# Value bias, value store and last normalisation of a cross-attention stage handed to other engines, first turn of its maxima one head later

## The chip, the cores and the metric

One core of a Trainium2 chip runs the whole program. The metric is the device time of one execution in microseconds, the median of several runs.

## The reference, cut to what matters

The program is two decoder layers of six blocks. The change acts in the second block, a cross-attention over 16 items of 128 channels and 256 positions with 16 heads of 8 channels:

```python
q = jnp.einsum('oc,bct->bot', Wq, target) + bq[None, :, None]
k = jnp.einsum('oc,bcs->bos', Wk, source) + bk[None, :, None]
v = jnp.einsum('oc,bcs->bos', Wv, source) + bv[None, :, None]
...
dot = jnp.einsum('bhdt,bhds->bhts', q, k) / math.sqrt(HEAD_DIM)
mask = target_mask[:, :, :, None] * source_mask[:, :, None, :]
dot = mask * dot - (1.0 - mask) * NEG
amap = jax.nn.softmax(dot, axis=-1) * mask
out = jnp.einsum('bhts,bhds->bhdt', amap, v)
...
x = _layernorm(x + out, axis=-1)
```

## The kernel before

The cross-attention is a software pipeline over the 16 items: each step `u` runs 16 heads `n`, and in one head TensorE makes the scores of item `u+1` for their maxima (stage B) and the scores of item `u` again for the exponentials (stage C). VectorE takes the maxima, ScalarE the exponentials. GpSimd splits eight heads' maxima into three bf16 parts; TensorE transposes the parts ("turns" them: half 0 behind head 11, half 1 behind head 2 of the next step), ScalarE copies them out one head later, and a DMA puts them into the rows of the stack that stage C reads from head 0 (half 0) and head 8 (half 1). Around this lie the projections of item `u+3` (head 0), with their copy on ScalarE (head 1) and their masking and splitting on GpSimd, the values of item `u+2` (head 3) with a bias add on VectorE and a masked store on GpSimd, and the residual and normalisation of item `u-2`. GpSimd's order in a step is fixed: the residual of `u-2`, the splitting of the projections, the root for the normalisation, the split of maxima half 0, the value store, the split of maxima half 1.

Of the kernel before, what the change touches and what calls it, by code (L numbers as in the profile page):

```python
# [17 lines left out]
BF16 = mybir.dt.bfloat16  # L18
ALU = mybir.AluOpType
# [3 lines left out]
P = 128  # L23
# [37 lines left out]
PROJECT = (0,0,3,3)  # L61
TURN0, TURN1 = 11, 2

# [129 lines left out]
def self_attention_0(nc, signals, ins, sb_, need_alone, psum, x_res, ident, identb, half, w_qk, w_v, w_o,  # L193
# [6 lines left out]
    with ExitStack() as ctx:  # L200
# [80 lines left out]
        with nc.Block() as block:  # L281
            @block.sync
            def _(sp):
# [54 lines left out]
                for u in range(-3, NPAIR):  # L338
                    if u == 0:
                        cross.store_rows(sp)  # L340
                    step(u, stages_of(u))
                for u in range(-3, NB):
# [133 lines left out]
            def _(act):  # L476
# [46 lines left out]
                for u in range(-3, NPAIR):  # L523
                    step(u, stages_of(u))
                for u in range(-1, NB + 1):
                    cross_step(u)
# [104 lines left out]
            def _(pool):  # L631
# [59 lines left out]
                for u in range(-3, NPAIR):  # L691
                    step(u, stages_of(u))
                cross_step(-3)
                cross_step(-2)
# [5 lines left out]
class CrossConstants:  # L700
# [5 lines left out]
    def __init__(self, ctx, nc, ins, sb_):  # L706
        def sb(name, shape, dt=F32):
            return sb_("a1_" + name, shape, dt, ctx)

        self.bass, self.inputs = nc, ins  # L710
        self.w_q, self.w_k, self.w_v = sb("w_q", [P, P]), sb("w_k", [P, P]), sb("w_v", [P, P])
        self.biases = sb("biases", [P, 2])
        self.b_q = sb("b_q", [P, 1])
        self.b_v = sb("b_v", [P, P])
        self.upper = sb("upper", [P, 2])
        self.mask_row = sb("mask_row", [P, NB, T1])
        self.mask_col = sb("mask_col", [P, NB, KC])
        self.v_pad = sb("v_pad", [P, 3, KC, H1, 32])
        self.mask_b = sb("mask_b", [NB, T1])
        self.kinds = sb("mask_src", [NB, PARTS, T1])  # L720
        self.left = sb("mask_left", [NB, PARTS, T1])
        self.parts = sb("mask_parts", [NB, PARTS, PARTS, T1], BF16)
        self.rows = sb("mask_rows", [NB, 16, 2, T1], BF16)
        self.scratch = nc.dram_tensor("mask_scratch", [NB, 2, 2, 8, 2 * T1], BF16).ap()
        self.loads = 7 * 16
        names = ("a1_mask_loaded", "a1_loaded", "a1_prepared", "a1_cleared", "a1_mask_saved")
        self.mask_loaded, self.loaded, self.prepared, self.cleared, self.rows_stored = (ctx.enter_context(nc.semaphore(n)) for n in names)
# [5 lines left out]
    def fetch(self, sp):  # L733
        loads = ((self.w_q[:], self.inputs["l0x_q"]), (self.w_k[:], self.inputs["l0x_k"]), (self.w_v[:], self.inputs["l0x_v"]),
                 (self.mask_row[:], self.inputs["mask"].unsqueeze(0).broadcast_to([P, NB, T1])),
                 (self.b_v[:], self.inputs["l0x_bv"].broadcast_to([P, P])), (self.mask_col[:], self.inputs["mask_col"]),
                 (self.upper[:], self.inputs["upper"]))
        for dst, src in loads:
            sp.dma_start(dst, src).then_inc(self.loaded, 16)
        assert self.loads == 16 * len(loads)  # L740

    def store_rows(self, sp):

        sp.wait_ge(self.prepared, PREPARED)
        for e in range(2):
            sp.dma_start(self.scratch[:, :, e], self.rows[:].rearrange("b (x m) s t -> b x m (s t)", x=2)) \
                .then_inc(self.rows_stored, 16)

    def clear(self, pool):
        pads = self.v_pad[:].rearrange("p s c (k q) w -> p (s c) k q w", k=QUADS)  # L750
        self.bass.gpsimd.memset(self.v_pad[:], 0.0).then_inc(self.cleared, 1)
        pool.wait_ge(self.cleared, 1)
        for n in range(QUADS):
            at = (n * DH1 + 16) % 32
            self.bass.gpsimd.memset(pads[:, :, n, :, at:at + DH1], 1.0).then_inc(self.cleared, 1)
# [32 lines left out]
def cross_attention_0(ctx, nc, signals, ins, sb_, need_alone, psum, x_res, identb, half, cross, before):  # L788
# [9 lines left out]

    w_q, w_k, w_v, b_q, b_v, biases = cross.w_q, cross.w_k, cross.w_v, cross.b_q, cross.b_v, cross.biases
    upper, mask_row, mask_col, v_pad, scratch = cross.upper, cross.mask_row, cross.mask_col, cross.v_pad, cross.scratch  # L800
# [7 lines left out]
    probs = before.stack[:].rearrange("p s t -> p (s t)")[:, probs_at:probs_at + 16 * BANK].bitcast(F32).rearrange("p (n t) -> p n t", n=8)  # L808
    v_tmp = sb("v_tmp", [P, KC, P])
    neg_max = sb("neg_max", [P, 2, 2, 2, 4])  # L810
# [8 lines left out]
    mean_var = sb("mean_var", [P, 2])  # L819
    var_eps = sb("var_eps", [P, 1])  # L820
    rstd = sb("rstd", [P, 1])
    src_loaded = [Signal(ctx.enter_context(nc.semaphore(f"a1_src_loaded{s}")), 0, 16) for s in range(3)]
# [7 lines left out]
    v_done = signal("v_done", 1)  # L830
    v_added = signal("v_added", 1)
    padded = signal("padded", 4)
    max_scores = signal("max_scores", H1)
# [15 lines left out]
    moments = signal("moments", 1)  # L849
    eps_added = signal("eps_added", 1)  # L850
    rooted = signal("rooted", 1)
    done = signal("done", 1)
# [55 lines left out]
    def tensor(pe):  # L908

        def step(u):  # L910
# [16 lines left out]
            def project_values(kc):  # L927
                if kc == 0:
                    if a == 0:
                        need(pe, before.max_copied, NPAIR - 1, 2)  # L930
                    if a in (1, 2):
                        need(pe, before.added, NPAIR - 1, a)
                    need(pe, summed, u - 2, 2)
                mm = pe.matmul(psum[:, turn_bank, kc * P:(kc + 1) * P], source[:, a % 3, kc * P:(kc + 1) * P],
                               w_v[:], start=True, stop=True)
                if kc == KC - 1:
                    mm.then_inc(v_done.sem, 1)

            def weigh(w, k, kc):

                if kc == 0:
                    need(pe, exps, w, 4 * k + 4)
                    if k == 0:
                        need(pe, padded, w, 4)
                        need(pe, max_copied, w, 2)
                for qd in range(4):
                    mm = pe.matmul(psum[32 * qd:32 * qd + 32, PV[w % 3], k // 2 * T1:(k // 2 + 1) * T1],  # L947
                                   v_pad[:, w % 3, kc, 4 * k + qd],
                                   probs[:, (4 * k + qd) % 8, kc * T1:(kc + 1) * T1],
# [4 lines left out]
            def turn_max(w, j):  # L954
                need_alone(pe, max_split, w, 4 * (j + 1))
                if j == 0 and "A" in stages:
                    need_alone(pe, v_added, a, 1)
                if j:
# [44 lines left out]
    def scalar(act):  # L1003

        def step(u):
            stages = stages_of(u)
            p, b, d = u + 3, u + 1, u + -1
            def copy_max(w, j):
# [5 lines left out]
            for n in range(H1):  # L1014
                if "P" in stages and n == PROJECT[1] + 1:
                    if p == 0:
# [6 lines left out]
                    nc.scalar.activation(qk[:, 1], psum[:, QKB, T1:2 * T1], ACT.Identity, bias=biases[:, 1:2]) \  # L1023
                        .then_inc(qk_copied.sem, 1)
                if "D" in stages and n == 4:

                    need(act, weighted, d, QUADS)
# [16 lines left out]
    def vector(dve):  # L1044
        def step(u):
            stages = stages_of(u)
            a, b, d, e = u + 2, u + 1, u + -1, u + -2
            for n in range(H1):
# [3 lines left out]
                if "E" in stages and n == 5:  # L1052
                    need_alone(dve, stated, e, 1)
                    nc.vector.bn_aggr(mean_var[:], stats[:]).then_inc(moments.sem, 1)
                if "E" in stages and n == 10:
                    need(dve, rooted, e, 1)
                    nc.vector.tensor_scalar(x_res[:, e], y[:], mean_var[:, 0:1], rstd[:],
                                            ALU.subtract, ALU.mult).then_inc(done.sem, 1)
                if "D" in stages and n in (6, 7):
# [9 lines left out]
                if "D" in stages and n in (9, 11, 13, 15):  # L1069
# [3 lines left out]
                    nc.vector.reciprocal(r_den[:, part], r_den[:, part]).then_inc(inverted.sem, 1)  # L1073
                if "A" in stages and n == PROJECT[3] + 2:
                    need(dve, v_done, a, 1)
                    need(dve, padded, a - 1, 4)
                    nc.vector.tensor_tensor(v_tmp[:], psum[:, PV[b % 3], 0:D].rearrange("p (c o) -> p c o", c=KC),
                                            b_v[:].unsqueeze(1).broadcast_to([P, KC, P]), ALU.add).then_inc(v_added.sem, 1)
                if "B" in stages:
# [9 lines left out]
    def gpsimd(pool):  # L1089
# [13 lines left out]
        def step(u):  # L1103
# [29 lines left out]
            if "E" in stages:  # L1133
                need_alone(pool, moments, e, 1)
                nc.gpsimd.tensor_scalar(var_eps[:], mean_var[:, 1:2], 1.0, LN_EPS, ALU.mult, ALU.add).then_inc(eps_added.sem, 1)
                need_alone(pool, eps_added, e, 1)
                nc.gpsimd.tensor_tensor(rstd[:], var_eps[:], half[:, 0:1], ALU.pow).then_inc(rooted.sem, 1)
            if "B" in stages:
                split_max(b, 0)
            if "A" in stages:  # L1140

                if a == 0:
                    pool.wait_ge(cross.cleared, 1 + QUADS)
                need_alone(pool, v_added, a, 1)
                need_alone(pool, weighted, u - 1, QUADS)
                col = mask_col[:, a].unsqueeze(2).unsqueeze(3).broadcast_to([P, KC, 4, DH1])
                for k in range(QUADS):
                    src = v_tmp[:].rearrange("p c (q k d) -> p c q k d", q=4, k=4)[:, :, :, k]
                    nc.gpsimd.tensor_tensor(v_pad[:, a % 3, :, 4 * k:4 * k + 4, DH1 * k:DH1 * (k + 1)], src, col, ALU.mult) \
                        .then_inc(padded.sem, 1)  # L1150
            if "B" in stages:
# [1322 lines left out]
```

## Time and profile before

| what | value |
| --- | --- |
| time, median of 3 runs | 1058.52 us (1056.98 to 1058.91) |
| the profiled execution | 1052.26 us, span 1050.5 us |
| granted TensorE clock over the span | 0.902 |
| busy, share of the span | PE 79%, PEld 54%, DVE 59%, ACT 42%, POOL 40% |
| 250 to 450 us: L973 waits of PE and PEld for the maxima L1084 | 12.3 and 46.5 us |
| 250 to 450 us: L962 (the turn) waits of PE for POOL's split L1101 | 12.0 us, 11 times |
| 250 to 450 us: L983 waits of PE and PEld for the DMA of the turned maxima | 5.0 and 9.0 us, 11 times each |
| 250 to 450 us: POOL's waits for the maxima L1084 | 41.1 us, 11 times |

PE is TensorE's matmuls, PEld its weight loads, DVE VectorE, ACT ScalarE and POOL GpSimd; L962 is line 962 of the kernel. The clock is a share of full speed. Idle time in brackets stands before an instruction, with what ended it. The shares are averages over six blocks; the change lies within the second of them, about 205 to 490 us.

### The profile page before, as it was taken

The page shows a single profiled execution, that of the slowest core. Times are in us where ns is not written, and L with a number is a line of the kernel's source. Part 1 is how long each engine was busy: PE and PEld are TensorE (multiplying, and loading weights), DVE is VectorE, ACT ScalarE, POOL GpSimd, SP SyncE. Part 2 cuts the span into 40 slices and gives each one's busy share as a digit, 9 for nine tenths or more (in the row PEclk, how much of TensorE's full clock was granted, in tenths as well). Part 3 has the DMA queues.
Part 4 walks back from the last instruction along what each step waited for, and adds up shares of the span by engine and source line. Part 5 has one row for each costly group of instructions (what it writes and reads, how often), then busy time and mean ns, then how long its engine had stood idle before and what let it go on. Part 6 is the DMA issues. An engine that isn't in the chain of part 4 may idle for free. (4 is left out here: it accounts for less than half of the span.)

```text
span 1050.5 us, 19209 instructions
## 1 busy us (share of the span) xinstructions
PE 830.6 (79%) x6562; PEld 568.6 (54%) x6563; DVE 623.2 (59%) x1315; ACT 440.1 (42%) x1004; POOL 416.0 (40%) x693
## 2 busy tenths in 40 slices
PE   3699989868878888876619599952877778999996
PEld 3466666523323333322206488842767666878885
DVE  6456776568787878886184111103676986555554
ACT  1133332317666666666313144422656644233221
POOL 4655443265656565633117300015667652010000
PEclk8699999959899888999759799985989898999999
DMA  3945733032222223210792333333211100000000
GB/s 103 217 81 114 189 71 63 28 94 75 68 74 77 72 68 84 63 49 2 253 366 106 105 120 120 120 120 103 71 36 56 31 1 1 1 21 1 21 22 20
DMA packets 90696, 86.27 MB, mean 82 GB/s; under 512 B 8713, under 2 KB 86497, under 8 KB 89905
## 3 DMA queue, kind: packets, MB, share of 16 engines
q1 hardware_dynamic: 87537, 76.77, 26.5%
q0 software_dynamic: 3072, 8.39, 2.5%
q8 instruction: 49, 0.80, 0.3%
q14 instruction: 38, 0.31, 0.1%
HBM read 39.98 MB, written 19.40 MB: 57 GB/s over the span
## 5 line engine op out<-in xcount | busy, mean ns | idle before, releaser
L1084 DVE TENSOR_REDUCE a_neg_max<-psum 128x2 f32<-128x512 f32 x256 | 165.8, 673 | 44.4 <-PE psum L973 43.5
L1036 ACT ACTIVATE stack<-psum 128x512 f32<-128x512 f32 x256 | 147.0, 596 | 67.5 <-PE psum L983 66.4
L973 PE MATMUL psum<-stack 64*128 64x256 bf16 x512 | 100.2, 294 | 22.1 <-DVE a_neg_max L1084 20.9
L1848 PE MATMUL psum<-by_token,a_w_parts 128*128 128x512 f32 x432 | 112.4, 409 | 0.0
L983 PE MATMUL psum<-stack 64*128 64x256 bf16 x512 | 99.3, 286 | 8.3 <-DMA stack<-a_max_rows 7.8
L1848 PEld LDWEIGHTS psum<-by_token,a_w_parts 128*128 128x128 f32 x432 | 82.5, 192 | 15.7
L947 PE MATMUL psum<-stack,a_v_pad 128*32 128x256 f32 x1024 | 86.4, 411 | 3.8 <-ACT a_max_rows L1011 1.7
L973 PEld LDWEIGHTS psum<-stack 64*128 64x128 bf16 x512 | 32.5, 98 | 98.2 <-DVE a_neg_max L1084 69.6
L578 DVE TENSOR_REDUCE neg_max<-psum 128x4 f32<-128x512 f32 x64 | 43.7, 685 | 50.2 <-PE psum L444 50.2
L1618 DVE COPY m_r_t<-psum 128x512 f32<-128x512 f32 x24 | 15.6, 686 | 86.0 <-PE psum L1529 86.0
L498 ACT ACTIVATE probs<-psum 128x512 f32<-128x512 f32 x64 | 38.6, 603 | 64.3 <-PE psum L423 64.3
L2068 ACT ACTIVATE a_xt<-psum 128x512 f32<-128x512 f32 x36 | 21.5, 598 | 103.5 <-PE psum L1848 103.5
L1869 PE MATMUL psum<-a_down_parts,a_result 128*128 128x256 f32 x432 | 57.9, 284 | 6.4 <-DVE a_result L2234 6.4
L1869 PEld LDWEIGHTS psum<-a_down_parts,a_result 128*128 128x128 f32 x432 | 56.0, 191 | 10.5 <-DVE a_result L2234 6.8
L1549 PE MATMUL psum<-m_w,m_a_t 128*128 x192 | 44.6, 385 | 4.6 <-ACT m_a_t L1585 4.6
L2384 POOL TENSOR_SCALAR a_y_var_eps<-a_y_mean_var 128x2 f32<-128x2 f32 x8 | 1.5, 192 | 116.5 <-DVE a_y_mean_var L2250 116.3
L2324 POOL COPY a_idx_cur<-idx 128x4 int32<-128x4 int32 x8 | 1.5, 187 | 113.3 <-POOLq L1415 113.3
L983 PEld LDWEIGHTS psum<-stack 64*128 64x128 bf16 x512 | 30.5, 96 | 22.1 <-DMA stack<-a_max_rows 13.5
L1549 PEld LDWEIGHTS psum<-m_w,m_a_t 128*128 128x128 f32 x192 | 35.5, 190 | 11.7 <-issue 7.4
L356 PE MATMUL psum<-xt,l_qk 128*128 128x256 f32 x128 | 36.8, 444 | 6.1 <-DMA sin<-in_sin 6.1
L2223 DVE TENSOR_TENSOR a_q_pad<-a_xt,psum 128x512 f32<-128x512 f32 x32 | 22.0, 687 | 31.1 <-PE psum L1848 27.3
L441 PE MATMUL psum<-mask_qk,identb 128*128 128x512 bf16 x64 | 25.6, 399 | 17.8 <-DMA stack<-parts 17.6
(293 smaller groups left out, 1944.5 us busy)
## 6 DMA issues: line engine op xcount, KB each, us to landing
stack<-parts SPq DMA_DIRECT2D x48, 256.0 KB, 5.0
stack<-parts SPq DMA_DIRECT2D x96, 128.0 KB, 2.6
expert_rows<-m_zeros SPq DMA_DIRECT2D x1, 6144.0 KB, 25.7
m_r_tok<-expert_rows SPq DMA_DIRECT2D x12, 512.0 KB, 4.3
expert_results<-m_y_tok SPq DMA_DIRECT2D x12, 512.0 KB, 3.2
stack<-mask_scratch SPq DMA_DIRECT2D x32, 128.0 KB, 2.7
m_w<-in_l0m_w SPq DMA_DIRECT2D x1, 4096.0 KB, 22.5
m_w<-in_l0m_w SPq DMA_DIRECT2D x1, 2816.0 KB, 12.0
```

The source lines that it names most:

```text
L356: mm = pe.matmul(psum[:, bank, c * PAIR:(c + 1) * PAIR], w_qk[:, kc, n * D + c * P:n * D + (c + 1) * P], xt[:, a % 4, kc], start=kc == 0, ...
L441: pe.matmul(psum[:, B[n % 2]], identb[:], mask_qk[:], start=True, stop=False, skip_group_check=True)
L498: nc.scalar.activation(probs[:, n % 4], psum[:, C[n % 2]], ACT.Exp, scale=DK0 ** -0.5) \
L578: nc.vector.tensor_reduce(neg_max[:, j, c, 4 * r:4 * r + 4], psum[:, B[n % 2]].rearrange("p (h t) -> p h t", t=P), AX.X, ALU.max, negate=T ...
L947: mm = pe.matmul(psum[32 * qd:32 * qd + 32, PV[w % 3], k // 2 * T1:(k // 2 + 1) * T1], v_pad[:, w % 3, kc, 4 * k + qd], probs[:, (4 * k + ...
L973: mm = pe.matmul(psum[:, B[n % 2], qc * T1:(qc + 1) * T1], head[:, 0, qc * P:(qc + 1) * P], head[:, 1], start=True, stop=True)
L983: mm = pe.matmul(psum[:, C[n % 2], kc * T1:(kc + 1) * T1], head[:, 1, kc * P:(kc + 1) * P], head[:, 0], start=True, stop=True)
L1036: nc.scalar.activation(probs[:, (n ^ 1) % 8], psum[:, C[n % 2]], ACT.Exp).then_inc(exps.sem, 1)
L1084: nc.vector.tensor_reduce(neg_max[:, j, :, n % 2, n % 8 // 2], psum[:, B[n % 2]].rearrange("p (c t) -> p c t", t=T1), AX.X, ALU.max, negat ...
L1549: mm = pe.matmul(psum[:, k, 0:D], a_t[:, k, c], w2[:, bass.ds(expert[k] * HC + c, 1)].squeeze(1), start=c == 0, stop=c == HC - 1)
L1848: mm = pe.matmul(psum[:, (GATE, UP)[n][i % 2]].rearrange("p (b t) -> p b t", t=P), w_parts[:, wp, n, kc, t * P:(t + 1) * P], ht_parts[:, 4 ...
L1869: mm = pe.matmul(psum[:, 6 + j // 2, j % 2 * D:(j % 2 + 1) * D], act_parts[:, i % 2, ap, j * P:(j + 1) * P], down_parts[:, wp, t], start=t ...
```

## The change

The bias of the values is split into three bf16 rows and added by a matmul of ones against them, into the bank that the value projection then accumulates into. The masked store of the values moves from GpSimd to ScalarE, two activations in head 5, and VectorE's bias add is gone. The last normalisation moves from VectorE (head 10) to ScalarE (head 9) as `rstd * y + shift`, with two more small operations on GpSimd. The turn of half 0 and its copy come one head later.

```diff
-TURN0, TURN1 = 11, 2
+TURN0, TURN1 = 12, 2
...
             def project_values(kc):
...
                     need(pe, summed, u - 2, 2)
+                    if a == 0:
+                        pe.wait_ge(cross.loaded, cross.loads + PARTS * 16)
+                    pe.matmul(psum[:, turn_bank, 0:KC * P], cross.bias_ones[:], cross.bias_parts[:], start=True, stop=False,
+                              skip_group_check=True)
                 mm = pe.matmul(psum[:, turn_bank, kc * P:(kc + 1) * P], source[:, a % 3, kc * P:(kc + 1) * P],
-                               w_v[:], start=True, stop=True)
+                               w_v[:], start=False, stop=True, skip_group_check=True)
...
                 if j == 0 and "A" in stages:
-                    need_alone(pe, v_added, a, 1)
+                    need_alone(pe, padded, a, KC)
...
+                if "A" in stages and n == PROJECT[3] + 2:
+                    if a == 0:
+                        act.wait_ge(cross.cleared, 1 + QUADS)
+                    need(act, v_done, a, 1)
+                    need(act, weighted, u - 1, QUADS)
+                    for kc in range(KC):
+                        nc.scalar.activation(cross.values(a % 3, kc),
+                                             psum[:, PV[b % 3], kc * P:(kc + 1) * P].rearrange("p (q k d) -> p k q d", q=4, k=4),
+                                             ACT.Copy, scale=mask_col[:, a, kc:kc + 1]).then_inc(padded.sem, 1)
+                if "E" in stages and n == 9:
+                    need(act, rooted, e, 2)
+                    nc.scalar.activation(x_res[:, e], y[:], ACT.Identity, scale=rstd[:], bias=shift[:]).then_inc(done.sem, 1)
...
-                if "E" in stages and n == 10:
-                    need(dve, rooted, e, 1)
-                    nc.vector.tensor_scalar(x_res[:, e], y[:], mean_var[:, 0:1], rstd[:],
-                                            ALU.subtract, ALU.mult).then_inc(done.sem, 1)
...
-                if "A" in stages and n == PROJECT[3] + 2:
-                    need(dve, v_done, a, 1)
-                    need(dve, padded, a - 1, 4)
-                    nc.vector.tensor_tensor(v_tmp[:], psum[:, PV[b % 3], 0:D].rearrange("p (c o) -> p c o", c=KC),
-                                            b_v[:].unsqueeze(1).broadcast_to([P, KC, P]), ALU.add).then_inc(v_added.sem, 1)
...
                 nc.gpsimd.tensor_scalar(var_eps[:], mean_var[:, 1:2], 1.0, LN_EPS, ALU.mult, ALU.add).then_inc(eps_added.sem, 1)
-                need_alone(pool, eps_added, e, 1)
+                nc.gpsimd.tensor_scalar(neg_mean[:], mean_var[:, 0:1], -1.0, 0.0, ALU.mult, ALU.add).then_inc(eps_added.sem, 1)
+                need_alone(pool, eps_added, e, 2)
                 nc.gpsimd.tensor_tensor(rstd[:], var_eps[:], half[:, 0:1], ALU.pow).then_inc(rooted.sem, 1)
+                need_alone(pool, rooted, e, 1)
+                nc.gpsimd.tensor_tensor(shift[:], neg_mean[:], rstd[:], ALU.mult).then_inc(rooted.sem, 1)
...
-                for k in range(QUADS):
-                    src = v_tmp[:].rearrange("p c (q k d) -> p c q k d", q=4, k=4)[:, :, :, k]
-                    nc.gpsimd.tensor_tensor(v_pad[:, a % 3, :, 4 * k:4 * k + 4, DH1 * k:DH1 * (k + 1)], src, col, ALU.mult) \
-                        .then_inc(padded.sem, 1)
```

The three rows of the bias are made once, by five small GpSimd operations and three DMAs in the first block.

## Rows read from the trace of the kernel before

**Rows 1.** Timeline of PE, 299 to 318 us: start, length, instruction, idle before it.

```profile
309.06 0.28 PE L973 MATMUL psum<-stack 64*128 64x256 bf16 x1
...
310.96 0.27 PE L962 MATMUL psum<-identb,a_max_parts 128*24 128x128 bf16 x2 [1.50 <-POOL a_max_parts L1101]
...
315.16 0.60 PE L983 MATMUL psum<-stack 64*128 64x256 bf16 x2 [0.23 <-DMA stack<-a_max_rows]
```

**Rows 2.** Timeline of POOL in the same step.

```profile
302.58 1.28 POOL L1119 TENSOR_TENSOR xt<-xt,a_mask_row 128x512 f32<-128x512 f32 x1
...
308.72 0.55 POOL L1137 TENSOR_TENSOR a_rstd<-a_var_eps,half 128x1 f32<-128x1 f32 x1 [0.18 <-POOL a_var_eps L1135]
```

**Rows 3.** Timeline of ACT in the same step.

```profile
300.98 0.47 ACT L1023 ACTIVATE xt<-psum,a_biases 128x256 f32<-128x256 f32 x1
...
307.59 0.60 ACT L1036 ACTIVATE stack<-psum 128x512 f32<-128x512 f32 x1 [0.35 <-PE psum L983]
...
312.12 0.35 ACT L1011 COPY a_max_rows<-psum 24x256 bf16<-24x256 bf16 x1
```

More of the change, by code:

```diff
@@ L340, in _ @@
                         cross.store_rows(sp)
+                    if u == 5:
+                        cross.spread_bias(sp)
                     step(u, stages_of(u))
@@ L524, in _ @@
                     step(u, stages_of(u))
-                for u in range(-1, NB + 1):
+                for u in range(-1, NB + 2):
                     cross_step(u)
@@ L692, in _ @@
                     step(u, stages_of(u))
+                    if u == 3:
+                        cross.split_bias(pool)
                 cross_step(-3)
@@ L713, in __init__ @@
         self.b_q = sb("b_q", [P, 1])
-        self.b_v = sb("b_v", [P, P])
         self.upper = sb("upper", [P, 2])
@@ L717, in __init__ @@
         self.mask_col = sb("mask_col", [P, NB, KC])
-        self.v_pad = sb("v_pad", [P, 3, KC, H1, 32])
+        self.v_pad = sb("v_pad", [P, 3, KC, QUADS * (P + DH1)])
+        self.bias_row = sb("bias_row", [1, P])
+        self.bias_left = sb("bias_left", [1, KC, P])
+        self.bias_rows = sb("bias_rows", [1, PARTS, KC, P], BF16)
+        self.bias_parts = sb("bias_parts", [PARTS, KC * P], BF16)
+        self.bias_ones = sb("bias_ones", [PARTS, P], BF16)
         self.mask_b = sb("mask_b", [NB, T1])
@@ L735, in fetch @@
                  (self.mask_row[:], self.inputs["mask"].unsqueeze(0).broadcast_to([P, NB, T1])),
-                 (self.b_v[:], self.inputs["l0x_bv"].broadcast_to([P, P])), (self.mask_col[:], self.inputs["mask_col"]),
+                 (self.bias_row[:], self.inputs["l0x_bv"]), (self.mask_col[:], self.inputs["mask_col"]),
                  (self.upper[:], self.inputs["upper"]))
@@ L747, in store_rows, with values, split_bias, spread_bias @@
                 .then_inc(self.rows_stored, 16)
+    def values(self, slot, kc):
+        return self.v_pad[:, slot, kc].rearrange("p (k w) -> p k w", k=QUADS)[:, :, 0:P].rearrange("p k (q x) -> p k q x", q=4)[:, :, :, 0:DH1]
+    def split_bias(self, pool):
+        pool.wait_ge(self.loaded, self.loads)
+        self.bass.gpsimd.memset(self.bias_ones[:], 1.0).then_inc(self.prepared, 1)
+        row = self.bias_row[:].unsqueeze(1).broadcast_to([1, KC, P])
+        rows = [self.bias_rows[:, n] for n in range(PARTS)]
+        self.bass.gpsimd.tensor_scalar(rows[0], row, 1.0, 0.0, ALU.mult, ALU.add).then_inc(self.prepared, 1)
+        pool.wait_ge(self.prepared, PREPARED + 2)
+        self.bass.gpsimd.tensor_tensor(self.bias_left[:], row, rows[0], ALU.subtract).then_inc(self.prepared, 1)
+        pool.wait_ge(self.prepared, PREPARED + 3)
+        self.bass.gpsimd.tensor_scalar(rows[1], self.bias_left[:], 1.0, 0.0, ALU.mult, ALU.add).then_inc(self.prepared, 1)
+        pool.wait_ge(self.prepared, PREPARED + 4)
+        self.bass.gpsimd.tensor_tensor(rows[2], self.bias_left[:], rows[1], ALU.subtract).then_inc(self.prepared, 1)
+    def spread_bias(self, sp):
+        sp.wait_ge(self.prepared, PREPARED + 5)
+        for n in range(PARTS):
+            sp.dma_start(self.bias_parts[n:n + 1], self.bias_rows[:, n].rearrange("o c t -> o (c t)")).then_inc(self.loaded, 16)
     def clear(self, pool):
-        pads = self.v_pad[:].rearrange("p s c (k q) w -> p (s c) k q w", k=QUADS)
+        pads = self.v_pad[:, :, :, 0:H1 * 32].rearrange("p s c (k q w) -> p (s c) k q w", k=QUADS, w=32)
         self.bass.gpsimd.memset(self.v_pad[:], 0.0).then_inc(self.cleared, 1)
@@ L797, in semaphore @@
         return ctx.enter_context(nc.semaphore("a1_" + name))
-    w_q, w_k, w_v, b_q, b_v, biases = cross.w_q, cross.w_k, cross.w_v, cross.b_q, cross.b_v, cross.biases
+    w_q, w_k, w_v, b_q, biases = cross.w_q, cross.w_k, cross.w_v, cross.b_q, cross.biases
     upper, mask_row, mask_col, v_pad, scratch = cross.upper, cross.mask_row, cross.mask_col, cross.v_pad, cross.scratch
@@ L808, in cross_attention_0 @@
     probs = before.stack[:].rearrange("p s t -> p (s t)")[:, probs_at:probs_at + 16 * BANK].bitcast(F32).rearrange("p (n t) -> p n t", n=8)
-    v_tmp = sb("v_tmp", [P, KC, P])
     neg_max = sb("neg_max", [P, 2, 2, 2, 4])
@@ L820, in cross_attention_0 @@
     var_eps = sb("var_eps", [P, 1])
+    neg_mean, shift = sb("neg_mean", [P, 1]), sb("shift", [P, 1])
     rstd = sb("rstd", [P, 1])
@@ L830, in cross_attention_0 @@
     v_done = signal("v_done", 1)
-    v_added = signal("v_added", 1)
-    padded = signal("padded", 4)
+    padded = signal("padded", KC)
     max_scores = signal("max_scores", H1)
@@ L849, in cross_attention_0 @@
     moments = signal("moments", 1)
-    eps_added = signal("eps_added", 1)
-    rooted = signal("rooted", 1)
+    eps_added = signal("eps_added", 2)
+    rooted = signal("rooted", 2)
     done = signal("done", 1)
@@ L943, in weigh @@
                     if k == 0:
-                        need(pe, padded, w, 4)
+                        need(pe, padded, w, KC)
                         need(pe, max_copied, w, 2)
@@ L947, in weigh @@
                     mm = pe.matmul(psum[32 * qd:32 * qd + 32, PV[w % 3], k // 2 * T1:(k // 2 + 1) * T1],
-                                   v_pad[:, w % 3, kc, 4 * k + qd],
+                                   v_pad[:, w % 3, kc, (4 * k + qd) * 32:(4 * k + qd + 1) * 32],
                                    probs[:, (4 * k + qd) % 8, kc * T1:(kc + 1) * T1],
@@ L1006, in step @@
             stages = stages_of(u)
-            p, b, d = u + 3, u + 1, u + -1
+            p, a, b, d, e = u + 3, u + 2, u + 1, u + -1, u + -2
             def copy_max(w, j):
@@ L1135, in step @@
                 nc.gpsimd.tensor_scalar(var_eps[:], mean_var[:, 1:2], 1.0, LN_EPS, ALU.mult, ALU.add).then_inc(eps_added.sem, 1)
-                need_alone(pool, eps_added, e, 1)
+                nc.gpsimd.tensor_scalar(neg_mean[:], mean_var[:, 0:1], -1.0, 0.0, ALU.mult, ALU.add).then_inc(eps_added.sem, 1)
+                need_alone(pool, eps_added, e, 2)
                 nc.gpsimd.tensor_tensor(rstd[:], var_eps[:], half[:, 0:1], ALU.pow).then_inc(rooted.sem, 1)
+                need_alone(pool, rooted, e, 1)
+                nc.gpsimd.tensor_tensor(shift[:], neg_mean[:], rstd[:], ALU.mult).then_inc(rooted.sem, 1)
             if "B" in stages:
                 split_max(b, 0)
[L1140 to L1146, printed above, removed]
-                for k in range(QUADS):
-                    src = v_tmp[:].rearrange("p c (q k d) -> p c q k d", q=4, k=4)[:, :, :, k]
-                    nc.gpsimd.tensor_tensor(v_pad[:, a % 3, :, 4 * k:4 * k + 4, DH1 * k:DH1 * (k + 1)], src, col, ALU.mult) \
-                        .then_inc(padded.sem, 1)
             if "B" in stages:
```

## The prediction

> A cross-attention step takes about 16.9 us, and GpSimd's fixed order sets it: TensorE waits 1.50 us at the turn of the maxima, 310.96 us, for a split that follows the root, which ends at 309.27 us [rows 1, 2]. Behind that the maxima's copy ends at 312.47 and their DMA releases the next step's head 0 at 315.16, 2.7 us later, already with a short wait [rows 1, 3].
>
> The change frees VectorE of two operations and GpSimd of the value store, but GpSimd does that store behind the split, in slack. Ahead of the split it gains two small operations, about 0.6 us by my estimate. The turn one head later hides this and most of the 1.50 us.
>
> The cost is on ScalarE. In head 9 it must now wait for root and shift, at about 309.85, while its exponential of that head started at 307.59 [rows 2, 3]. Exponentials 9 to 11 then run from about 310.3 to 312.1, the weighing in head 12 needs them, and turn, head 13 and the copy follow: the copy would end near 314.3 rather than 312.47, and head 0 come 1.8 us late. The next projection copies come late by as much. GpSimd begins their masking at 302.58, 1.13 us behind the copy's end at 301.45 [rows 2, 3]; so 0.7 us of the 1.8 reaches GpSimd in each step. VectorE's relief should give some 0.2 back: 0.5 us over 15 steps, 7.5 us.
>
> The strongest way to the other side: ScalarE catches up and the step stays bound by maxima, split and turn; a head of about 0.9 us leaves this loop against 0.6 us added, VectorE sheds 0.7 us, and at 0.5 us a step the kernel ends near 1051 us.
>
> I predict 1066 us, with a range of 1049 to 1077; faster 0.26, same 0.12, slower 0.62.

## The result, and the profile after

The changed kernel is slower, by about three times what was forecast.

| what | before | after |
| --- | --- | --- |
| time, median | 1057.75 us (1049.55 to 1058.91, 4 runs) | 1082.49 us (1081.16 to 1085.27, 4 runs) |
| ratio to before | | 1.0253 (95%: 1.0219 to 1.0287) |
| the profiled execution | 1052.26 us, span 1050.5 us | 1082.36 us, span 1080.6 us |
| granted TensorE clock over the span | 0.902 | 0.886 |
| a cross-attention step, mean of ten in the middle | 17.14 us | 18.67 us |

The step is read off the traces from the sixth key projection to the sixteenth: 265.7 to 437.1 us before, 272.2 to 458.9 us after, 1.53 us more a step. The spans of the two profiled executions differ by 30.1 us, more than the medians do. Of this, 28.9 us lie in the second block, whose last normalisation begins at 504.6 us before and at 533.5 us after. They are made up of 6.5 us up to the sixth key projection (two steps that fill the pipeline took 15.11 and 15.09 us before and 17.96 and 18.20 us after), 15.3 us in the ten steps, and 7.1 us behind the last key projection.

The waits in the changed kernel, 250 to 450 us (engine and line, what it waited for, us in total, times, longest):

```profile
POOL a_max_parts L1129 <- DVE a_neg_max L1118: 56.1, 12, 5.8
...
PEld psum L1015 <- DMA stack<-a_max_rows: 21.0, 11, 2.0
PE psum L1015 <- DMA stack<-a_max_rows: 17.6, 11, 1.8
POOL xt L1153 <- ACT xt L1055: 12.6, 9, 3.8
ACT x_res L1068 <- POOL a_shift L1174: 12.4, 9, 2.2
```

TensorE's wait for the split of the maxima (12.0 us before) is gone from this list. In its place the wait for the DMA of the turned maxima has grown from 5.0 to 17.6 us, GpSimd waits for the copy of the projections (12.6 us), and ScalarE for the new shift (12.4 us). One step on PE, the changed kernel's answer to [rows 1]:

```profile
338.25 0.28 PE L1005 MATMUL psum<-stack 64*128 64x256 bf16 x1 [0.54 <-DVE a_neg_max L1118]
...
340.69 0.64 PE L979 MATMUL psum<-stack,a_v_pad 128*32 128x256 f32 x8 [0.20 <-ACT stack L1079]
341.15 0.27 PE L994 MATMUL psum<-identb,a_max_parts 128*24 128x128 bf16 x2
...
345.36 0.42 PE L1015 MATMUL psum<-stack 64*128 64x256 bf16 x2 [1.77 <-DMA stack<-a_max_rows]
...
346.73 1.22 PE L948 MATMUL psum<-x_res,a_w_q 128*128 128x256 f32 x2
347.74 1.06 PE L952 MATMUL psum<-xt,a_w_k 128*128 128x256 f32 x2
```

The same step on POOL and on ACT, for [rows 2] and [rows 3]:

```profile
338.25 0.19 POOL L1174 TENSOR_TENSOR a_shift<-a_neg_mean,a_rstd 128x1 f32<-128x1 f32 x1 [0.18 <-DVE a_neg_max L1118]
...
339.69 0.22 POOL L1135 TENSOR_TENSOR a_max_parts<-a_rest,a_max_parts 128x16 bf16<-128x16 f32 x1 [0.18 <-POOL a_max_parts L1133]
...
349.86 1.27 POOL L1153 TENSOR_TENSOR xt<-xt,a_mask_row 128x512 f32<-128x512 f32 x1 [1.49 <-ACT xt L1055]
```

```profile
338.48 0.60 ACT L1068 ACTIVATE x_res<-a_y,a_shift,a_rstd 128x256 f32<-128x256 f32 x1 [1.04 <-POOL a_shift L1174]
338.99 2.14 ACT L1079 ACTIVATE stack<-psum 128x512 f32<-128x512 f32 x4
341.82 0.60 ACT L1079 ACTIVATE stack<-psum 128x512 f32<-128x512 f32 x1 [0.69 <-PE psum L1015]
342.32 0.34 ACT L1043 COPY a_max_rows<-psum 24x256 bf16<-24x256 bf16 x1
...
348.84 0.47 ACT L1053 ACTIVATE xt<-psum,a_b_q 128x256 f32<-128x256 f32 x1 [2.42 <-PE psum L952]
349.21 0.47 ACT L1055 ACTIVATE xt<-psum,a_biases 128x256 f32<-128x256 f32 x1
```

GpSimd has the split ready at 339.91, but the turn comes at 341.15, behind head 12's scores and its weighing, and this weighing waited for ScalarE's exponentials. ScalarE had worked without a gap since 338.48, when the shift released its normalisation. So in this step the split has 1.24 us of slack, and what GpSimd holds up is the shift. The copy comes behind one more exponential and ends at 342.66; its DMA releases head 0 at 345.36, 2.70 us later. From head 0 it goes on to the projections, their copy, GpSimd's masking at 349.86, and so to the next root and shift. This is a closed loop: in most steps GpSimd now waits for the copy of the projections, where in the kernel before it did so for 4.2 us, 7 times, and came late to it in the other steps.

Two things lengthen the loop: the copy of the maxima comes late, and ScalarE waits in head 9. The experiments separate them in part.

### The profile page after: what moved, and what is told of

It is laid out like the page before. It is cut to its first block and busy times, and to the rows that moved or that the text cites. A ratio compares the mean times of both kernels' runs of the same rounds, so it can differ in the third digit from the quotient of the medians.

```text
span 1080.6 us, 19187 instructions
## 1 busy us (share of the span) xinstructions
PE 847.0 (78%) x6546; PEld 578.5 (54%) x6579; DVE 616.4 (57%) x1283; ACT 451.7 (42%) x1052; POOL 407.9 (38%) x666
## 5 line engine op out<-in xcount | busy, mean ns | idle before, releaser
L1079 ACT ACTIVATE stack<-psum 128x512 f32<-128x512 f32 x256 | 144.5, 590 | 69.8 <-PE psum L1015 69.0
L1015 PE MATMUL psum<-stack 64*128 64x256 bf16 x512 | 103.5, 303 | 29.2 <-DMA stack<-a_max_rows 25.5
L1005 PE MATMUL psum<-stack 64*128 64x256 bf16 x512 | 103.7, 304 | 19.4 <-DVE a_neg_max L1118 18.5
L979 PE MATMUL psum<-stack,a_v_pad 128*32 128x256 f32 x1024 | 94.3, 446 | 6.1 <-ACT stack L1079 3.4
L1005 PEld LDWEIGHTS psum<-stack 64*128 64x128 bf16 x512 | 34.4, 101 | 93.4 <-DVE a_neg_max L1118 64.4
L1015 PEld LDWEIGHTS psum<-stack 64*128 64x128 bf16 x512 | 33.0, 100 | 45.9 <-DMA stack<-a_max_rows 30.4
L979 PEld LDWEIGHTS psum<-stack,a_v_pad 128*32 128x32 f32 x1024 | 21.4, 114 | 39.2 <-issue 23.6
```

What stands on the lines that cost most here:

```text
L1005: mm = pe.matmul(psum[:, B[n % 2], qc * T1:(qc + 1) * T1], head[:, 0, qc * P:(qc + 1) * P], head[:, 1], start=True, stop=True)
L1015: mm = pe.matmul(psum[:, C[n % 2], kc * T1:(kc + 1) * T1], head[:, 1, kc * P:(kc + 1) * P], head[:, 0], start=True, stop=True)
L1079: nc.scalar.activation(probs[:, (n ^ 1) % 8], psum[:, C[n % 2]], ACT.Exp).then_inc(exps.sem, 1)
```

## Experiments

Theory T: the later turn and copy are the main cause. Theory W, that of the prediction: ScalarE's wait in head 9 is. Theories S and P are about what is left once the turn is put right: in S it is the value store on ScalarE or the bias matmul, in P the two GpSimd operations ahead of the split. The runs of before beside the first four have a median of 1053.28 us, those beside the last two 1053.50 us.

### The turn and its copy one head later, nothing else

```diff
 # the kernel before
-TURN0, TURN1 = 11, 2
+TURN0, TURN1 = 12, 2
```

> The kernel before with only the turn of half 0 and its copy one head later. If the later turn is the main cause (theory T: the copy waits for one more exponential, and its 2.7 us of DMA binds head 0 of the next step), each of some 16 steps grows by 0.9 to 1.6 us: 1072 to 1083 us. If ScalarE's wait for the shift in head 9 is the main cause (theory W), little happens here: 1056 to 1062 us.

Measured: 1072.81 us, ratio 1.0175 (1.0127 to 1.0224). This one constant makes 19.5 us by the medians in the kernel before. A step took 18.29 us in the profile, the mean of the same ten. PE in this kernel:

```profile
338.63 0.28 PE L962 MATMUL psum<-identb,a_max_parts 128*24 128x128 bf16 x2
...
342.84 0.39 PE L983 MATMUL psum<-stack 64*128 64x256 bf16 x2 [1.34 <-DMA stack<-a_max_rows]
...
345.19 1.06 PE L924 MATMUL psum<-xt,a_w_k 128*128 128x256 f32 x2
```

and ACT:

```profile
339.32 0.60 ACT L1036 ACTIVATE stack<-psum 128x512 f32<-128x512 f32 x1 [0.41 <-PE psum L983]
339.81 0.35 ACT L1011 COPY a_max_rows<-psum 24x256 bf16<-24x256 bf16 x1
```

From turn to copied rows are 1.53 us (338.63 to 340.16), from there to head 0 of the next step 2.68, from there to the key projection 2.35. T holds here. W cannot explain this run: ScalarE has no normalisation in it.

### The changed kernel with the turn back

```diff
 # the changed kernel
-TURN0, TURN1 = 12, 2
+TURN0, TURN1 = 11, 2
```

> The changed kernel with the turn back behind head 11. T: nearly all of the loss is gone, 1057 to 1063 us. W: the exponentials 9 to 12 still queue behind the wait for the shift, the copy gains about the one exponential of 0.5 us and head 12's weighing, 0.6 us: 1.1 us a step of 1.65, 1063 to 1069 us.

Measured: 1066.11 us, ratio 1.0130 (1.0101 to 1.0159). About half of the loss of 1.0253 is back, not nearly all as T had it (1057 to 1063 us); the number is in the range of W. So turn and copy are a large part, and something else costs 1.3% beside them. The parts do not add: 1.75% and 1.30% are more than 2.53%, since both lengthen the same loop.

The wait that W names is plain in this kernel. PE and ACT in one step:

```profile
356.63 0.59 PE L952 MATMUL psum<-xt,a_w_k 128*128 128x256 f32 x2
...
368.27 0.60 PE L1015 MATMUL psum<-stack 64*128 64x256 bf16 x2 [2.07 <-ACT stack L1079]
368.87 0.37 PE L994 MATMUL psum<-identb,a_max_parts 128*24 128x128 bf16 x2
```

```profile
367.14 0.60 ACT L1068 ACTIVATE x_res<-a_y,a_shift,a_rstd 128x256 f32<-128x256 f32 x1 [3.14 <-POOL a_shift L1174]
```

ScalarE stood 3.14 us for the shift, TensorE 2.07 us for the exponentials behind it, and the turn came 12.24 us behind the key projection, against 10.99 in the kernel before (299.97 to 310.96).

### The normalisation on ScalarE in head 14

```diff
 # the changed kernel; the second run also has TURN0 = 11
-                if "E" in stages and n == 9:
+                if "E" in stages and n == 14:
                     need(act, rooted, e, 2)
```

> The changed kernel with the normalisation still on ScalarE but in head 14, where root and shift are long done; the turn stays behind head 12. W: ScalarE no longer waits in head 9, turn and copy come over 1 us earlier, 1058 to 1066 us. T: the turn stays late for other reasons, 1074 to 1082 us.

> The changed kernel with both put right: turn behind head 11, normalisation on ScalarE in head 14. Left of the change are the bias matmul, the value store on ScalarE and two more small GpSimd operations. T and W both expect the loss gone, 1052 to 1062 us. If a third part (value store on ScalarE in head 5, theory S) costs much, it stays above 1066 us.

Measured: with the turn behind head 12 1075.90 us, ratio 1.0211 (1.0182 to 1.0239); with it behind head 11 1068.58 us, ratio 1.0152 (1.0124 to 1.0179). Both intervals overlap those of the same kernels with the normalisation in head 9 (1.0253 and 1.0130). In the first of them ScalarE idled for the shift in 2 of 16 steps (8.5 us), against 12 of 16 (22.8 us) in the changed kernel. W, which expected 1058 to 1066 us, falls as the main cause. That the wait costs nothing is not shown: the first kernel is 6.6 us faster than the change, of which 4.5 us is the difference of the runs of before, and in its profile the ten middle steps took 17.82 us against 18.67, while the steps around them took longer, so that its last normalisation begins only 1.8 us sooner (531.7 against 533.5 us).

For the second kernel both T and W had expected 1052 to 1062 us, and both missed; it lies where S put it, above 1066. With the normalisation in head 14, turn and copy behind head 11 bring only 0.6% (1.0211 to 1.0152). The wait had moved to TensorE; PE and POOL there:

```profile
388.66 0.27 PE L994 MATMUL psum<-identb,a_max_parts 128*24 128x128 bf16 x2 [2.51 <-POOL a_max_parts L1135]
```

```profile
385.31 0.19 POOL L1170 TENSOR_SCALAR a_neg_mean<-a_mean_var 128x1 f32<-128x1 f32 x1
385.69 0.55 POOL L1172 TENSOR_TENSOR a_rstd<-a_var_eps,half 128x1 f32<-128x1 f32 x1 [0.18 <-POOL a_neg_mean L1170]
386.42 0.19 POOL L1174 TENSOR_TENSOR a_shift<-a_neg_mean,a_rstd 128x1 f32<-128x1 f32 x1 [0.18 <-DVE a_neg_max L1118]
386.67 0.20 POOL L1129 TENSOR_SCALAR a_max_parts<-a_neg_max 128x16 bf16<-128x16 f32 x1
```

The two small operations lie ahead of the split in GpSimd's fixed order. The last of them, the shift, ends 9.44 us behind the key projection, where the root ended 8.81 us behind it, in the steps in which GpSimd starts the masking 2.11 us behind the projection (in the changed kernel 329.00 to 338.44): 0.63 us more ahead of the split. The turn waits for the split for 0.77 to 2.95 us in the middle steps here, against 0.62 to 1.82 before. In the step shown it comes 12.08 us behind the key projection, nearly where it came with the normalisation in head 9. So GpSimd's chain sets the turn in both kernels, once by the shift and once by the split, and the place of the normalisation hardly matters there.

### The turn later, its copy not

```diff
 # the kernel before with TURN0 = 12
-                if "B" in stages and n == TURN0 + 1:
+                if "B" in stages and n == TURN0:
                     copy_max(b, 0)
```

> The kernel before with the turn of half 0 one head later, as in the run that did this alone, but with ScalarE's copy of it kept behind the exponential of head 12, ahead of that of head 13. If the later turn costs by the loop turn, copy, DMA, head 0 of the next step (theory T, as narrowed), the copy ends 0.8 us earlier in a step than with both one head later (the exponential of head 13 and its scores leave the loop): some 11 us of the 19.5 us come back, 1058 to 1065 us beside about 1053 of before. If the cost lies elsewhere (TensorE's order, the maxima), under 3 us come back: 1069 to 1075 us.

Measured: 1050.88 us, ratio 0.9978 (0.9956 to 1.0001). Not 11 of 19.5 us came back but all of them, more than was expected. So in the kernel before the turn behind head 12 costs nothing; the copy behind exponential 13 does. The ten middle steps took 16.42 us on average in the profile, against 18.29 with the late copy. PE and ACT in one step:

```profile
325.96 0.28 PE L962 MATMUL psum<-identb,a_max_parts 128*24 128x128 bf16 x2
...
329.32 0.39 PE L983 MATMUL psum<-stack 64*128 64x256 bf16 x2 [0.49 <-DMA stack<-a_max_rows]
...
330.21 0.70 PE L920 MATMUL psum<-x_res,a_w_q 128*128 128x256 f32 x2
330.74 0.59 PE L924 MATMUL psum<-xt,a_w_k 128*128 128x256 f32 x2
```

```profile
326.27 0.36 ACT L1011 COPY a_max_rows<-psum 24x256 bf16<-24x256 bf16 x1
```

From turn to copied rows are 0.67 us (325.96 to 326.63) against 1.53, from there to head 0 2.69 as ever, and from head 0 to the key projection 1.42 against 2.35. The last difference was not in the expectation: it is the clock. The stretches around head 0 (us, busy times by engine, granted clock third from the end), in the kernel with turn and copy both later:

```profile
341.00:343.00 2.00, 0.53 (x4) 0.23 (x4) 1.58 (x3) 0.51 (x1) 0.42 (x2) 1.00 0.09 18
343.00:345.00 2.00, 2.00 (x12) 0.94 (x11) 0.00 (x0) 0.60 (x1) 1.46 (x4) 0.55 0.65 203
345.00:347.00 2.00, 2.00 (x15) 0.93 (x18) 0.21 (x1) 0.71 (x2) 1.09 (x2) 0.60 0.23 56
```

and in the one with the copy early, behind a wait of 0.49 us in head 0 at 313.11:

```profile
312.00:316.00 4.00, 3.26 (x32) 1.64 (x33) 2.21 (x5) 2.02 (x5) 1.76 (x6) 1.00 0.45 133
316.00:320.00 4.00, 3.95 (x48) 1.75 (x41) 3.88 (x10) 4.00 (x10) 3.35 (x5) 1.00 0.03 8
```

Where TensorE had been busy for only 0.53 of 2 us, waiting 1.34 us for the DMA, the projections behind it ran at half clock; behind a wait of 0.49 us they ran at the full one.

### The values alone

```diff
 # the changed kernel
-TURN0, TURN1 = 12, 2
+TURN0, TURN1 = 11, 2
...
-                if "E" in stages and n == 9:
-                    need(act, rooted, e, 2)
-                    nc.scalar.activation(x_res[:, e], y[:], ACT.Identity, scale=rstd[:], bias=shift[:]).then_inc(done.sem, 1)
...
+                if "E" in stages and n == 10:
+                    need(dve, rooted, e, 1)
+                    nc.vector.tensor_scalar(x_res[:, e], y[:], mean_var[:, 0:1], rstd[:],
+                                            ALU.subtract, ALU.mult).then_inc(done.sem, 1)
...
-                nc.gpsimd.tensor_scalar(neg_mean[:], mean_var[:, 0:1], -1.0, 0.0, ALU.mult, ALU.add).then_inc(eps_added.sem, 1)
...
-                nc.gpsimd.tensor_tensor(shift[:], neg_mean[:], rstd[:], ALU.mult).then_inc(rooted.sem, 1)
```

> The changed kernel with the turn back behind head 11 and the normalisation put back whole: on VectorE in head 10, without the two small GpSimd operations. Only the bias matmul and the value store on ScalarE are left of the change. Theory P (the two GpSimd operations ahead of the split are what is left of the loss once the turn is put right): 1047 to 1057 us, beside about 1053 of before. Theory S (the value store on ScalarE in head 5, or the bias matmul, is what is left): 1062 to 1068 us.

Measured: 1056.69 us, ratio 1.0025 (1.0004 to 1.0046), in the range of P. The bias matmul and the value store on ScalarE cost 3.2 us by the medians, although VectorE lost its bias add and GpSimd its value store. S falls. By difference, the normalisation with its two GpSimd operations is worth about 1.0% with the turn behind head 11 (1.0130 less 1.0025); it was not run alone, so P is supported by the 0.63 us and the waits above and not shown apart from the normalisation's move.

## Why the prediction was right about the side and wrong about the size and the step

**The side.** Slower was forecast, at 1066 us and at most 1077; it became 1082.49 us. The measured loss is 24.7 us, the forecast one 7.5.

**The main cause.** In every cross-attention step ScalarE copies the transposed maxima of the next item out of PSUM, and a small DMA puts them where head 0 of the next step reads them. The change moved both the transpose on TensorE and this copy one head later, and the copy had no slack. In the kernel before, moving transpose and copy together, nothing else, took the time from 1053.28 to 1072.81 us (ratio 1.0175); moving the transpose and leaving the copy behind the exponential of head 12 gave 1050.88 us against 1053.50 (0.9978). In the changed kernel, putting both back took the ratio from 1.0253 to 1.0130, about half of the loss and the largest part that the runs show; with the normalisation moved on to head 14 it took it from 1.0211 to 1.0152 only. That it is the copy and not the transpose was shown in the kernel before alone.

**The step that failed.** The prediction held that the transpose one head later would hide GpSimd's longer chain and most of TensorE's 1.50 us of waiting. It hid that wait, and in the kernel before the later transpose by itself was indeed free; but no cost was put on the copy's own move to behind one more exponential. With copy and transpose both one head later it was 1.53 us from the transpose to the copied rows, with the copy left in head 12 0.67 us. The DMA behind it takes 2.7 us with the copy early or late, and TensorE then stood in head 0 for 1.31 to 1.77 us in the middle steps of the changed kernel, where it had stood for 0.20 to 0.70 us before.

**The mechanism blamed instead.** The prediction put the whole lateness of the copy down to ScalarE's wait in head 9 for root and shift. The wait is real: 22.8 us of ScalarE's idle time over the 16 steps. It is also on the path that the prediction drew, through exponentials, weighing, transpose, head 13 and copy: in the changed kernel the weighing of head 12 (TensorE's product of exponentials and values) waited 0.20 us for exponentials that had run without a gap since the shift, while GpSimd's split of the maxima had been ready for 1.24 us when the transpose began. But it is not what makes the loss. In the kernel before, with transpose and copy one head later and no normalisation on ScalarE at all, the ratio was already 1.0175. With the normalisation moved to head 14, where it seldom waits, the changed kernel took 1075.90 us (1.0211, interval 1.0182 to 1.0239), which is not told apart from the 1.0253 (1.0219 to 1.0287) of the change; with transpose and copy also put back, 1068.58 us against 1066.11. What the wait costs in the changed kernel stays open: in the profiles the ten middle steps fell from 18.67 to 17.82 us without it, and the steps around them grew. That the copy would end near 1.8 us late was about right in the trace (12.50 us behind the key projection in the step that the prediction read, 13.48 to 14.75 in the middle steps after). This agreement is in part luck, since in the kernel before with transpose and copy one head later, and no such wait, it already ended 12.78 to 13.87 us behind.

**The mis-sized term.** Of the 1.8 us by which head 0 is late, 0.7 were to reach GpSimd and 0.2 to be given back, 0.5 us a step. The profile shows 1.53 us a step (17.14 to 18.67). The slack of 1.13 us between the copy of the projections and their masking was read in a step whose projections ran at full clock. In the steps of the kernel before whose projections ran at half clock GpSimd was already waiting for that copy, as in the very next one:

```profile
319.19 0.47 ACT L1023 ACTIVATE xt<-psum,a_biases 128x256 f32<-128x256 f32 x1
```

```profile
319.84 1.28 POOL L1119 TENSOR_TENSOR xt<-xt,a_mask_row 128x512 f32<-128x512 f32 x1 [0.33 <-ACT xt L1023]
```

In the changed kernel this became the rule: the projections took 1.22 and 1.06 us behind a DMA wait of 1.77 us, at a granted clock of 0.50 to 0.65, and GpSimd's masking began at once behind the copy. Head 0 to the key projection took 1.42 us at the full clock and 2.35 at the half, in two kernels that differ in the copy's place alone. The Trainium skill, page "TensorE: Matmul & The Clock Gate", section "What's actually happening", says that the clock has two levels and that recent activity of the array decides between them; the traces here show these two levels, 0.50 and 1.00.

**What was right.** The two small operations on GpSimd ahead of the split were priced at 0.6 us, and the profile has 0.63 (the shift, the last of them, ended 9.44 us behind the key projection, where the root had ended 8.81 us behind it). They and the normalisation's move remain as the second part: about 1.0%, by the difference between the changed kernel with transpose and copy put back (1.0130) and the same without the normalisation's move (1.0025). Whether the two operations or ScalarE's own 0.60 us make this was not run apart; moving the ScalarE part alone to head 14 made no difference clear of noise. That the value store on GpSimd lay in slack was right as well: taking it and the bias add away, for ScalarE's store and a bias matmul, gave 1.0025 (1.0004 to 1.0046).

**The strongest way to the other side** was that the later transpose shortens the loop of maxima, split and transpose. In part this is what the kernel before shows with the transpose one head later and the copy kept in head 12: the time was 0.9978 of before (0.9956 to 1.0001), just short of a clear gain. It did not come about in the change because the copy moved too.

## What to carry to other kernels

When a transpose moves later, follow its result on to the last reader before believing that it fills an idle slot: the copy queued behind it on another engine, the DMA behind that, and the first instruction of the next step. Work moved off a busy engine need not gain anything while a chain closed over several engines sets the step; here VectorE was relieved of its bias add and GpSimd of the value store, and the time was 1.0025 of before. Read slack in a step at either clock level, since a wait that lengthens can also slow what stands behind it.

## What the runs showed of the hardware

- Two DMAs of 6 KB each, issued on SyncE, took 2.68 to 2.70 us from the end of the ScalarE copy that releases them to the matmul that reads the rows, in the steps read in four kernels: before, changed, and before with the transpose moved, with and without its copy. The Trainium skill, page "DMA: Bandwidth & Descriptors", section "Anatomy of one DMA — SWDGE (gpsimd) path", has a fixed part of about 2.0 us for a DMA issued on GpSimd, whatever its size; no run here issues these two there.
- TensorE waits of 1.34 and 1.77 us in head 0 were followed by projections at half clock, waits of 0.49 us were not. A single wait does not settle it: in the kernel before with the transpose one head later and the copy kept in head 12, TensorE waited 1.16 us for the maxima in head 12 at 325.18 us and again at 341.38 us, and what followed ran at full clock the first time and at half clock the second. In that kernel the granted clock was 1.00, 0.97, 0.90 and 1.00 in the four stretches of 50 us from 250 us on; in the changed kernel it was 0.90, 0.80, 0.87 and 0.86.
- ScalarE took 0.60 us for the normalisation of 128x256 from SBUF (median of 16), VectorE 0.40 us for the same tile in the kernel before.
